# A gated cross-attention block on one core: another order of loads, fills and sums in the opening, and one swap in step 1

**Profiler page.** One profiled execution on the slowest core, in us unless ns is written; L12 is line 12 of the kernel. 1 busy time (PEld: TensorE's weight loads), 2 busy tenths in 40 slices (PEclk: granted clock), 3 DMA queues, 4 the chain that ended last, 5 costly groups with the idle time before them and its releaser, 6 DMA issues.

```text
span 331.9 us, 5047 instructions
## 1 busy us (share of the span) xinstructions
PE 321.3 (97%) x1886; PEld 284.8 (86%) x1886; DVE 224.2 (68%) x511; ACT 164.5 (50%) x339; POOL 121.2 (37%) x122
## 2 busy tenths in 40 slices
PE   7889999999899999999999999999999999999995
PEld 6278898789789888989888889998889998889994
DVE  4389986456676878887778865568576675543680
ACT  3489864475354465464665544235455425542411
POOL 4353011006314632966244752350531522830121
PEclk9999999999999999999999999999999999999998
DMA  3993000070000000000000000000000019100011
GB/s 108 395 342 111 1 2 0 0 253 1 0 2 0 1 2 0 3 1 0 2 0 3 0 0 2 0 2 0 0 3 1 2 47 235 35 0 2 0 65 67
DMA packets 10275, 14.02 MB, mean 42 GB/s; under 512 B 1259, under 2 KB 8841, under 8 KB 10121
## 3 DMA queue, kind: packets, MB, share of 16 engines
q1 hardware_dynamic: 9889, 13.66, 12.7%
q10 hardware_dynamic: 296, 0.01, 0.0%
q0 software_dynamic: 64, 0.01, 0.0%
HBM read 11.58 MB, written 2.10 MB: 41 GB/s over the span
## 4 chain that ended last, share of the span: by engine, by line
PE 83%; DVE 10%; DMA 2%; ACT 2%; SPq 1%; issue 1%; POOL 0%; POOLq 0%; DVEq 0%; ACTq 0%
PE ps L1453 18%; PE ps L1455 17%; PE ps L1454 17%; PE ps L1616 10%; PE ps L1618 5%; PE ps L1638 5%; PE ps L1587 3%; DMA Wkv_s<-in_L_xattn_Wkv_dram 2%; PE ps L1569 2%; PE ps L1524 2%; DVE small L1090 1%; PE ps L1653 1%; DVE small L1113 1%; DVE kn L1226 1%; DVE Wql L1274 1%; PE ps L1473 1%
## 5 line engine op out<-in xcount | busy, mean ns | idle before, releaser
L567 POOL TENSOR_TENSOR E<-E,small 128x1248 f32<-128x1248 f32 x16 | 36.4, 2275 | 83.8 <-DVE small L1150 83.8
L1616 PE MATMUL ps<-VW,ph 128*128 128x512 f32 x160 | 58.7, 403 | 0.0
L830 ACT ACTIVATE ph<-ps 128x512 fp32r<-128x512 f32 (+1 forms) x48 | 23.5, 526 | 60.8 <-PE ps L1638 60.8
L1618 PE MATMUL ps<-VW,pl 128*128 128x256 f32 x160 | 44.9, 281 | 0.0
L1192 DVE TENSOR_TENSOR pl<-ps,ph 128x512 fp32r<-128x512 f32 (+1 forms) x48 | 27.4, 599 | 20.6 <-ACT ph L830 20.6
L1616 PEld LDWEIGHTS ps<-VW,ph 128*128 128x128 f32 x160 | 30.1, 188 | 6.9 <-issue 0.2
L1453 PE MATMUL ps<-Ah,xnh 128*128 128x390 f32 (+1 forms) x96 | 33.9, 353 | 0.0
L1454 PE MATMUL ps<-Al,xnh 128*128 128x390 f32 (+1 forms) x96 | 33.8, 352 | 0.0
L1455 PE MATMUL ps<-Ah,xnl 128*128 128x390 f32 (+1 forms) x96 | 33.8, 352 | 0.0
L1141 DVE TENSOR_TENSOR E<-ps,small 128x390 f32<-128x390 f32 (+1 forms) x48 | 27.2, 587 | 7.2 <-PE ps L1455 6.4
L561 POOL TENSOR_TENSOR xnl<-xf,xnh 128x512 fp32r<-128x512 f32 x8 | 11.2, 1394 | 54.8 <-ACT xnh L766 54.8
(11 more groups left out here) (204 smaller groups left out, 793.9 us busy)
## 6 DMA issues: line engine op xcount, KB each, us to landing
resid<-in_x_dram SPq DMA_DIRECT2D x4, 512.0 KB, 7.4
w_c<-in_L_ffn_Wc_dram SPq DMA_DIRECT2D x2, 768.0 KB, 7.6
out_dram<-yo SPq DMA_DIRECT2D x3, 512.0 KB, 7.9
Wkv_s<-in_L_xattn_Wkv_dram SPq DMA_DIRECT2D x2, 512.0 KB, 6.7
wq_raw<-in_L_xattn_Wq_dram SPq DMA_DIRECT2D x1, 1024.0 KB, 9.7
Wkv_s<-in_L_xattn_Wkv_dram SPq DMA_DIRECT2D x1, 1024.0 KB, 11.6
wqT<-in_L_xattn_WqT_dram SPq DMA_DIRECT2D x1, 1024.0 KB, 14.2
Wo_s<-in_L_xattn_Wo_dram SPq DMA_DIRECT2D x1, 1024.0 KB, 16.2
```

Source lines behind the costliest of these rows:

```text
L567: pool.tensor_tensor(E[:, t % 2, 0:PACK].rearrange("p (h j) -> p h j", h=HEADS), E[:, t % 2, 0:PACK].rearrange("p (h j) -> p h j", h=HEADS ...
L830: act.activation(ph[:, k0:k1, :], ps[:, BT[n % 2], 0:P * (k1 - k0)].rearrange("p (m t) -> p m t", t=P), ACT.Copy).then_inc(p_hi, 1)
L1616: pe.matmul(ps[:, BV, :], ph[:, m, :], VW[b][:, m, :, :].rearrange("p a c -> p (a c)"), start=m == 0, stop=False)
L1618: mm = pe.matmul(ps[:, BV, 0:D], pl[:, m, :], VWh[b][:, m, :], start=False, stop=m == KT - 1)
```

**Starting point.**

| what | before |
|---|---|
| time, median of 3 runs | 333.03 us |
| time of the profiled execution | 333.65 us |
| its span | 331.9 us |
| TensorE busy | 321.3 us (97%) |
| VectorE busy | 224.2 us (68%) |
| ScalarE busy | 164.5 us (50%) |
| GpSimd busy | 121.2 us (37%) |
| mean granted TensorE clock | 0.997 |

**Computes.**

```python
xn = layer_norm(layernorm(x), ln_in_g, ln_in_b)
cn = layer_norm(context, ln_ctx_g, ln_ctx_b)
q = xn @ Wq
k, v = split(cn @ Wkv)                 # 16 heads each, one null key and value more
q = l2_normalize(q) * q_scale
k = l2_normalize(k) * k_scale
attn = softmax(8.0 * q @ k.T)          # 78 keys
x = x + tanh(g_xattn) * layer_norm((attn @ v) @ Wo, ln_out_g, ln_out_b)
x = x + tanh(g_ffn) * ffn(layernorm(x))   # 3 masked steps, ended early
```

**Change tried.** Loads: q_scale, k_scale and the null value's row are issued by ScalarE, behind the four rows of norm parameters, instead of by the sync queue. The keys' weights come in one transfer of 1 MB with one semaphore, ahead of the first quarter of x, instead of as two halves around it.

GpSimd: the clearing of KB, and with it the first quarter of VB, starts only once the context's norm is there; two more quarters of VB are cleared once x's norm is there.

ScalarE: the squares of the first keys come ahead of the normed first tiles of x (which are made in one piece); values(2) ahead of squares(0). VectorE: key_sums(0) ahead of xn_whole(0), so the two low halves of Wq stand together behind xn_whole(0). TensorE: filler transposes of 24, 4 and 8 in place of 26, 2 and 2.

Step 1: VectorE takes the chunk of x out of PSUM ahead of the sum of the exponentials. `t == TPB + 1` is `t == 9` as before.

```diff
@@ sync
-            twice = [(4, q_scale.rearrange("(o n) -> o n", o=1)), (5, k_scale.rearrange("(o n) -> o n", o=1)),
-                     (6, null_kv[1:2, :])]
-            for a, src in twice:
-                sp.dma_start(rows[a:a + 1, 0:P].rearrange("o (s n) -> o s n", s=2),
-                             src.unsqueeze(1).to_broadcast([1, 2, HD])).then_inc(par_in, 16)
             wkv_v = Wkv.rearrange("(k p) n -> p k n", p=P)
-            sp.dma_start(Wkv_s[:, :, 0:512], wkv_v[:, :, 0:512]).then_inc(wk_in[0], 16)
+            sp.dma_start(Wkv_s[:, :, 0:INNER], wkv_v[:, :, 0:INNER]).then_inc(wk_in, 16)
             x_load(0)
-            sp.dma_start(Wkv_s[:, :, 512:INNER], wkv_v[:, :, 512:INNER]).then_inc(wk_in[1], 16)
             sp.dma_start(wq_raw[:, :, :], Wq.rearrange("(k p) n -> p k n", p=P)).then_inc(wq_in, 16)
@@ gpsimd
+            pool.wait_ge(nbc_ready, 1)
             pool.memset(KB[:, :, :, :], 0.0).then_inc(zeroed, 1)
+            pool.memset(VB[:, 0:2, :, :], 0.0).then_inc(zeroed, 1)
             pool.wait_ge(nbx_ready, 1)
-            for i in range(0, PAIRS - 2, 2):
+            for i in range(2, PAIRS - 2, 2):
                 pool.memset(VB[:, i:i + 2, :, :], 0.0).then_inc(zeroed, 1)
@@ scalar
             for a, src in enumerate((ln_in_g, ln_in_b, ln_ctx_g, ln_ctx_b)):
                 act.dma_start(rows[a:a + 1, :], src.rearrange("(o n) -> o n", o=1)).then_inc(gb_in, 16)
+            twice = [(4, q_scale.rearrange("(o n) -> o n", o=1)), (5, k_scale.rearrange("(o n) -> o n", o=1)),
+                     (6, null_kv[1:2, :])]
+            for a, src in twice:
+                act.dma_start(rows[a:a + 1, 0:P].rearrange("o (s n) -> o s n", s=2),
+                              src.unsqueeze(1).to_broadcast([1, 2, HD])).then_inc(par_in, 16)
             act.dma_start(gates[:, 0:1], g_xattn.partition_broadcast(P)).then_inc(gate_in, 16)
...
             first_norm()
-            first_z(0, 0, 2)
             keys(0, (1,))
-            first_z(0, 2, 4)
             squared_keys(0)
+            first_z(0)
             wq_high(0)
...
             values(1)
+            values(2)
             squares(0)
-            values(2)
             squares(1)
@@ vector
             first_norm()
+            key_sums(0)
             xn_whole(0)
-            key_sums(0)
             for h in range(DK):
...
                 probs_low(t - 1, 2)
+                if t in TURN:
+                    xn_whole(TURN[t])
                 if t == 1:
                     sum_exps(t)
-                if t in TURN:
-                    xn_whole(TURN[t])
@@ tensor
             def keys(b):
                 pe.wait_ge(cT_ready, DK)
+                pe.wait_ge(wk_in, 16)
                 for n in range(2):
-                    pe.wait_ge(wk_in[n], 16)
...
-            keep_busy(26)
+            keep_busy(24)
             turn_parameters()
-            keep_busy(2)
+            keep_busy(4)
             context_turn()
-            keep_busy(2)
+            keep_busy(8)
             keys(0)
             keys(1)
```

More of the change, by code:

```diff
@@ L290, in flamingo_block @@
         x_in = [sem(f"x_in{g}") for g in range(len(XG))]
-        gate_in, wq_in, wv_in, wo_in, wqT_in, ctx_dma, par_in, nullk_in, wm_in, wc_in = map(
-            sem, ("gate_in", "wq_in", "wv_in", "wo_in", "wqT_in", "ctx_dma", "par_in", "nullk_in", "wm_in",
+        gate_in, wq_in, wk_in, wv_in, wo_in, wqT_in, ctx_dma, par_in, nullk_in, wm_in, wc_in = map(
+            sem, ("gate_in", "wq_in", "wk_in", "wv_in", "wo_in", "wqT_in", "ctx_dma", "par_in", "nullk_in", "wm_in",
                   "wc_in"))
         y_out = [sem(f"y_out{c}") for c in range(CH)]
-        wk_in = [sem(f"wk_in{n}") for n in range(2)]
         y_last = sem("y_last")
@@ L1345, in _ @@
                     query_norms(NORMS[t])
-                if t == 9:
+                if t == TPB + 1:
                     hidden_low(n + 1)
@@ L1351, in _ @@
                     add_ffn(y)
-                if n is not None and t != 9:
+                if n is not None and t != TPB + 1:
                     hidden_low(n + 1)
```

**Estimate beforehand.** TensorE, busy 97% of the span, was taken to bound the kernel, with order of work and two short dependency chains deciding where the change acts. 333.0 - 1.2 (opening) - 0.1 (step 1) gave about 331.8 us, range 330.6 to 333.1.

**Outcome.** Change in run time: +0.93%.

| what | before | after |
|---|---|---|
| time, median | 333.16 us (333.02 to 333.81, 6 runs) | 336.41 us (335.5 to 337.0, 6 runs) |
| ratio after to before, 95% interval | | 1.0093 [1.0083, 1.0103] |
| span of the profiled execution | 331.9 us | 334.8 us |
| mean granted TensorE clock there | 0.997 | 0.990 |
| first product of the keys | 9.08 us | 12.63 us |

What follows compares the result with a forecast made beforehand.

Steps and rivals of the forecast that it cites:

- ScalarE pays for them ahead of its table load: Opening: ScalarE issuing the three parameter rows was estimated to put the context's norm back by 0.3 to 1.1 us.
- the fill no longer holds the context's variance: Opening: GpSimd's fill would stop holding VectorE's context variance, which took 1.14 us beside the 2.20 us fill.
- it would hold the parameter scaling: Rival, opening: the later fill holds VectorE's parameter scaling until it ends; time 333.9 us; chance of slower 0.06.
- eight fillers that delay the keys: Same rival's second half, opening: the eight fillers delay the keys too; together 333.9 us, chance of slower 0.06.
- The keys start near 9 us as before: Opening, TensorE: the keys' products start near 9 us, unchanged, but run without a 0.8 us hole between their halves.
- closing the hole: Opening, TensorE: the keys would run without the 0.8 us hole between their halves.
- The gain of the regrouped low halves: Opening, VectorE: low halves end near 21.2 instead of 23.0 us, key_sums(1) starts near 21.5; gain 1.2 us (0.8 to 1.6).
- Step 1 came out as argued: Step 1: TensorE's 1.3 us wait for x's chunk goes, but GpSimd's division still limits; about 0.1 us gained.

**Why the prediction was wrong.**

The forecast was 331.8 us, faster by 1.3; measured were 336.4, slower by 3.2.

**The main cause is the move of the three small parameter rows (q_scale, k_scale, the null value) from the front of the sync queue to ScalarE's.** With this move alone the kernel before went from 333.6 to 337.5 us. In the changed kernel the last row, issued by 4.19 us, could be used only at 8.80, and TensorE, which turns the parameters ahead of the context in its program, stood 2.6 us for it. With the rows put back on the sync queue and the rest of the change kept, the products of the keys ended at 17.8 instead of 21.1 us and the time fell from 336.4 to 334.3.

The end of the keys' products in the profiled executions shows by what way the move costs time; it went from 17.17 to 21.11 us, 3.94 us later. With the move kept, GpSimd's fills (its clearing of KB and VB) in their old place and TensorE's wait filled with idle work, it is 17.42: with TensorE kept busy, the late rows and the rest of the change together cost 0.25 us there, as the weights come earlier. Without that idle work it is 19.14, 1.72 us more, and that is TensorE's lowered clock. With the fills moved as well it is 21.11, another 1.97 us, for the fill now meets the late norm of the context.

**The step that failed: "ScalarE pays for them ahead of its table load", 0.3 to 1.1 us.** That was the forecast for how much later ScalarE's part of the context's norm would come; the landing of the rows was priced at nothing. The issuing itself took 2.07 us on ScalarE (2.16 to 4.23 us). The norming of the context started at 7.96 us, 2.06 us later than with the rows put back on the sync queue and 1.54 us later than before the change; with the rows moved alone it came 2.6 us later than before. So the term was too small. And the rows moved from ahead of the weights to behind them: before, they had all been issued by 3.10 us, with the weights following, and were turned at 6.55; now 1 MB of weights, x and Wq were issued by 2.8 us, and the rows became usable only where the DMA share dropped, at 8.8 us, and at 10.8 with the rows moved alone. That another engine issues a transfer did not take it out of the way of the others. The Trainium skill, in "DMA: Bandwidth & Descriptors", section "Issuing engines are not separate DMA queues", says that transfers started by either engine run on the same 16 DMA engines and interleave. The traces agree: 0.5 KB took over 4 us from the end of its issue to its use, beside full engines. Whether the landing was held by the bandwidth of the large transfers or by their place in the queues was not separated. Nor was ScalarE's delay separated from the landing by a run of its own. In the changed kernel the context's norm ended at 10.31 us and its turning followed at 10.36, so there ScalarE's delay and the fill ended last, and the row at 8.80 had made TensorE stand; with the rows moved alone the norm ended at 9.40 and the row at 10.79 ended last.

**A term that was missing: TensorE's clock.** TensorE stood from 6.2 to 8.8 us; the granted clock was 0.50 from about 8.7 to 15.5 us, and the 16 records of the keys took 8.48 us instead of 7.03. How much this is worth was shown with the rows still late and GpSimd's fills back in their old place: with 24 fillers (idle transposes) three of four executions took 334.8 to 335.0 us at a mean clock of 0.994 to 0.995, and with 38 fillers, which bridge the wait with idle work, eleven executions took 332.8 to 333.7 us at 0.998 or more. That is 1.5 us between medians (334.9 and 333.3; the kernel before took 333.4 and 333.6 beside them), nearly half as much as the whole loss, and it brought that kernel level with the one before (ratio 0.9993).

**The fill: seen, but on the wrong instruction and too cheap.** I said that the fill no longer holds the context's variance, which came true (0.17 instead of 1.14 us), and named as a rival that it would hold the parameter scaling, at 333.9 us. It held the norming of the context: 2.35 us instead of 0.41, ending 0.15 us after the fill of KB (10.16 us), and once, with 38 fillers, 3.75 us, through the fill of VB too. The other half of that rival, eight fillers that delay the keys, came true by the clock: at 0.50 they took 1.92 us instead of 1.04, and the keys started 0.9 us after their input was ready. With the fills put back alone, the time fell from 336.4 to 334.9 us. With the rows early, the same stall of 2.35 us cost nothing that shows, because the weights came later still (334.3 and 334.4 us with and without it). So the fill was dear only where the rows were late. The fill moved alone in the kernel before was not run. The Trainium skill, in "Trainium Architecture — The Big Picture", section "What this means for kernel authors", calls the port pair that VectorE and GpSimd share an exclusive lock. The durations here, which end 0.14 to 0.15 us after the fills, agree.

**"The keys start near 9 us as before": they started at 12.6, and at 10.4 at best.** In the changed kernel the weights were no hindrance: 1 MB, issued at 1.22 us, landed 5.4 us later, near 6.6. What held the keys was the late norm (10.31 us) and the idle transposes (fillers) at the low clock. The start at 10.4 us was in the kernel with the old fills and 38 fillers, where the row could be turned only at 8.54. With rows and fills both as before it is the weights: in one piece they reached TensorE at 10.7 us, against 9.08 for the first half before. There closing the hole gave 0.8 us and cost 1.6. No run had both the early rows and the earlier weights.

**The gain of the regrouped low halves, 1.2 us, was mis-sized: 0.3 at best.** TensorE's wait of 0.9 us for them did go. The prediction had the low halves end at 21.2 us; taking its own 1.20 us off 23.0 gives 21.8, and at best they ended at 22.3, as the second one waits 0.5 us for ScalarE's high half. And the work behind them starts with the sums of the second keys, which wait for ScalarE's squares; I had those near 21.5 us, on keys that end at 16, and they ended at 22.6. In the kernel with the old fills and the wait bridged by 38 fillers, where the keys end at 17.4, the second chunk of x was taken out at 24.02 us, against 24.29 before: 0.27 us, and a ratio of 0.9993, no measurable gain.

**Step 1 came out as argued.** TensorE's wait of 1.3 us for the chunk of x went, and one of 1.43 us for GpSimd's division took its place; the distance from where TensorE takes over as the limit (40.14 and 43.56 us) to the turning of the probabilities in step 1 (91.80 and 95.19) is 51.66 us before and 51.63 after. The swap is worth nothing, read from the trace and not run alone. Nor was the regrouping run with the weights in halves, so what it would give with the earlier keys stays open.

**What to carry to other kernels.**

When a small transfer that the next stage needs is moved behind large ones, price its landing and not only its issue, whoever issues it, and ask what is in flight when it leaves. Where TensorE must wait early in a kernel, fill the whole wait with idle work, and check that the filler covers the latest of the waits in a row; a stall can cost its length and then the clock. A fill on GpSimd that is moved off one VectorE instruction can fall on another, so look at what VectorE does while it would run.

**What the runs showed of the hardware that was not expected.**

One small row of 0.5 KB took 4.6 us from the end of its issue to its use (4.19 to 8.80 us), and 6.7 us (4.06 to 10.79) in the kernel with only the rows moved. The same issue on ScalarE or sync took about as long, 0.56 to 0.71 us each. The other way round, with the rows first on the sync queue, 1 MB of weights landed 7.4 us after the start of its issue, and without them 5.4 us. In the kernel before the weights were issued from 3.14 us, and the DMA share was only 0.06 between 4 and 6 us; after the change, with the weights issued first, it was 1.02 there. Why the engines stood is open.

How long TensorE had stood did not by itself tell whether and when its clock fell. In the changed kernel it fell after 2.5 us without work (6.2 to 8.7 us), and with the rows moved alone after 2.0 us (6.1 to 8.1 us), in both while TensorE still stood. With the fills put back it stood 2.2 us and the clock fell at 9.2 us, 0.6 us after work had begun again; with the whole change and 38 fillers it stood 2.0 us, and the clock fell at 12.9 us, 1.3 us after. In the kernel before a wait of 1.3 us between 7.8 and 9.1 us left it at 1.00. With rows and fills both as before, a wait of 2.3 us (8.4 to 10.7 us) left it at 1.00 in the profiled execution, but the mean clock of the four executions was 0.993, 0.994, 0.997 and 1.000, with 1.8 us between the two pairs of times.

VectorE's statistics of the context took 0.75 us beside GpSimd's fill in the kernel before and 0.75 us without it after the change, while the norming took 0.41 us alone and 2.35 us beside the fill: not every VectorE instruction is held.
